# A row-by-row fetch plan of its own for each graph convolution: one tile of 32 in the second, one of 48 in the third

### What does this kernel compute?

```python
def rgcn_conv(x, src, dst, etype, W, root, bias):
    xw = jnp.einsum('nd,rdo->rno', x, W)
    seg = etype * n + dst
    counts = jax.ops.segment_sum(jnp.ones(src.shape), seg, num_segments=r * n)
    norm = 1.0 / jnp.maximum(counts[seg], 1.0)
    msg = xw[etype, src] * norm[:, None]
    agg = jax.ops.segment_sum(msg, dst, num_segments=n)
    return agg + x @ root + bias
...
res = x @ res_w + res_b
h = res + relu(rgcn_conv(x, src, dst, edge_type, W1, root1, b1))
h = res + relu(rgcn_conv(h, src, dst, edge_type, W2, root2, b2))   # the second convolution
h = res + relu(rgcn_conv(h, src, dst, edge_type, W3, root3, b3))
```

### What does the change do?

The plan of the row-by-row fetch becomes a record for each layer. The first convolution has none, as now; the third keeps its spell of 12 groups with 6 and 5 rows a step; the second gets a spell of 8 groups (one tile of 32) with 8 rows a step on each queue, so 25 such tiles in the place of 16. Where GpSimd leaves out its tile, where the copy of `far` stands and how the step loops are unrolled follow from the spell.

```diff
+ByRows = namedtuple("ByRows", "spell sp act group start tiles")
+
+def by_rows(spell, sp, act, groups):
+    group = spell - SLOTS
+    assert spell % SLOTS == 0 and spell * (sp + act) >= P and max(sp, act) <= FAR_CELLS // 2
+    return ByRows(spell, sp, act, group, group + 1, groups // spell - 1)
...
-    SPELL = 12
-    FAR_GROUP = SPELL - SLOTS
-    FAR_START = FAR_GROUP + 1
-    FAR_TILES = GROUPS // SPELL - 1
     FAR_SLOTS = (0,)
-    FAR_SP, FAR_ACT = 6, 5
+    PLANS = (None, by_rows(8, 8, 8, GROUPS), by_rows(12, 6, 5, GROUPS))
...
-            far_body = FAR_GROUP // SLOTS
-            for i in range(SPELL // SLOTS):
+            turns = plan.spell // SLOTS
+            for i in range(turns):
                 body(i)
-            with pool.Fori(1, FAR_TILES) as m:
-                for b in range(SPELL // SLOTS):
-                    body(m * (SPELL // SLOTS) + b, FAR_SLOTS if b == far_body else ())
+            with pool.Fori(1, plan.tiles) as m:
+                for b in range(turns):
+                    body(m * turns + b, FAR_SLOTS if b == turns - 1 else ())
...
+            plan = PLANS[layer]
+            pace_sp = (plan.spell, -(-16 // plan.spell), 1) if plan and plan.sp else (SLOTS, LEAD)
+            pace_pe = (plan.spell, -(-16 // plan.spell), 1) if plan else (SLOTS, LEAD)
...
-                at, m = far_tile(s, k)
+                at, m = far_tile(plan, s, k)
-                cell, first_row, n = (0, at * FAR_SP, FAR_SP) if engine == SP else (
-                    FAR_CELLS // 2, SPELL * FAR_SP + at * FAR_ACT, FAR_ACT)
+                cell, first_row, n = (0, at * plan.sp, plan.sp) if engine == SP else (
+                    FAR_CELLS // 2, plan.spell * plan.sp + at * plan.act, plan.act)
...
-                        if not first and k == FAR_START and active(s, 0, GROUPS) and later(s, SPELL):
-                            m = s // SPELL if isinstance(s, int) else (s - k) // SPELL
+                        if plan and k == plan.start and active(s, 0, GROUPS) and later(s, plan.spell):
+                            m = s // plan.spell if isinstance(s, int) else (s - k) // plan.spell
                             act.wait_ge(far_landed, m * (P * 16))
                             nc.scalar.copy(rows[:, 0, :], far).then_inc(far_copied, 1)
```

More of the change, by code:

```diff
@@ L24 @@
+from collections import namedtuple
 from contextlib import ExitStack
@@ L38 @@
 WINDOW = 16
+FAR_CELLS = 16
 GROUP = 4
@@ L82, in build_gnn @@
     TILES = GROUPS * GROUP
-    SPELL = 12
-    FAR_GROUP = SPELL - SLOTS
-    FAR_START = FAR_GROUP + 1
-    FAR_TILES = GROUPS // SPELL - 1
     FAR_SLOTS = (0,)
-    FAR_SP, FAR_ACT = 6, 5
-    FAR_CELLS = 16
-    assert FAR_GROUP % SLOTS == 0 and (FAR_TILES * SPELL + FAR_GROUP + 1) * GROUP * P <= E
-    assert max(FAR_SP, FAR_ACT) <= FAR_CELLS // 2 and SPELL * FAR_SP + SPELL * FAR_ACT >= P
+    PLANS = (None, by_rows(8, 8, 8, GROUPS), by_rows(12, 6, 5, GROUPS))
+    assert len(PLANS) == LAYERS
+    assert all((f.tiles * f.spell + f.group + 1) * GROUP * P <= E for f in PLANS if f)
     BLOCKS = -(-(TILES + GROUP * SLOTS) // P)
@@ L770, in build_gnn, with gather_rows @@
         reset_flat = reset_tab.rearrange("t e -> (t e)")
-        def gather_rows(pool, table, reader_done, by_row=False):
+        def gather_rows(pool, table, reader_done, plan=None):
             def body(i, left_out=()):
@@ L785, in body @@
                                                     ).then_inc(row_landed[t], 16)
-            if not by_row:
+            if plan is None:
                 body(0)
@@ L791, in gather_rows @@
                 return
-            far_body = FAR_GROUP // SLOTS
-            for i in range(SPELL // SLOTS):
+            turns = plan.spell // SLOTS
+            for i in range(turns):
                 body(i)
-            with pool.Fori(1, FAR_TILES) as m:
-                for b in range(SPELL // SLOTS):
-                    body(m * (SPELL // SLOTS) + b, FAR_SLOTS if b == far_body else ())
-            for b in range(SPELL // SLOTS):
-                body(FAR_TILES * (SPELL // SLOTS) + b, FAR_SLOTS if b == far_body else ())
-            for i in range((FAR_TILES + 1) * (SPELL // SLOTS), GROUPS // SLOTS):
+            with pool.Fori(1, plan.tiles) as m:
+                for b in range(turns):
+                    body(m * turns + b, FAR_SLOTS if b == turns - 1 else ())
+            for b in range(turns):
+                body(plan.tiles * turns + b, FAR_SLOTS if b == turns - 1 else ())
+            for i in range((plan.tiles + 1) * turns, GROUPS // SLOTS):
                 body(i)
@@ L1212, in build_gnn, with far_tile @@
         far = take([P])
-        far_idx = take([FAR_TILES + 1, SPELL, FAR_CELLS], I32, 1, 16)
+        far_cells = take([max((f.tiles + 1) * f.spell for f in PLANS if f) * FAR_CELLS], I32, 1, 16)
         LEAD = 4
-        def far_tile(s, k):
-            at = (k + SPELL - FAR_START) % SPELL
+        def far_tile(far_plan, s, k):
+            at = (k + far_plan.spell - far_plan.start) % far_plan.spell
             if isinstance(s, int):
-                m = (s + SPELL - FAR_START) // SPELL
-                return at, m if 1 <= m <= FAR_TILES else None
-            return at, (s - k) // SPELL + (1 if k >= FAR_START else 0)
+                m = (s + far_plan.spell - far_plan.start) // far_plan.spell
+                return at, m if 1 <= m <= far_plan.tiles else None
+            return at, (s - k) // far_plan.spell + (1 if k >= far_plan.start else 0)
         def conv_sweep(layer, windows):
@@ L1233, in conv_sweep @@
             END = 13 if final else 12
+            plan = PLANS[layer]
+            far_idx = None if plan is None else far_cells[:, 0:(plan.tiles + 1) * plan.spell * FAR_CELLS].rearrange(
+                "p (m q r) -> p m q r", q=plan.spell, r=FAR_CELLS)
+            pace_sp = (plan.spell, -(-16 // plan.spell), 1) if plan and plan.sp else (SLOTS, LEAD)
+            pace_pe = (plan.spell, -(-16 // plan.spell), 1) if plan else (SLOTS, LEAD)
             def pair_base(engine, g):
@@ L1261, in far_rows @@
                     if isinstance(s, int) and at == 0 and m == 1:
-                        issuer.wait_ge(far_known, 64)
+                        issuer.wait_ge(far_known, 32 * sum(1 for share in (plan.sp, plan.act) if share))
                     _, nodes = nc.values_load_multi_w_load_instructions(
@@ L1271, in load_far_indices @@
             def load_far_indices(sp):
[L1273 to L1280, removed]
+                spell, tiles = plan.spell, plan.tiles
+                whole, here = tiles * spell * GROUP * P, plan.group * GROUP * P
+                for cell, at, n in ((0, here, plan.sp), (FAR_CELLS // 2, here + spell * plan.sp, plan.act)):
+                    if n:
+                        sp.dma_start(far_idx[:, 0:tiles, :, cell:cell + n],
+                                     src[0:whole].rearrange("(a m e) -> a m e", a=1, m=tiles)[:, :, at:at + spell * n]
+                                     .rearrange("a m (q r) -> a m q r", r=n)).then_inc(far_known, 16)
+                        sp.dma_start(far_idx[:, tiles, :, cell:cell + n],
+                                     src[whole + at:whole + at + spell * n].rearrange("(a q r) -> a q r", a=1, r=n)
+                                     ).then_inc(far_known, 16)
             with nc.Block() as block:
@@ L1284, in _ @@
                 def _(pool):
-                    gather_rows(pool, table, z_done, not first)
+                    gather_rows(pool, table, z_done, plan)
                     tables_rest(pool, windows)
@@ L1298, in step @@
                                              ).then_inc(side_landed[k], 16)
-                        if not first and active(s, 0, GROUPS):
+                        if plan and active(s, 0, GROUPS):
                             if isinstance(s, int) and s == 0:
                                 load_far_indices(sp)
-                            far_rows(sp, SP, s, k)
+                            if plan.sp:
+                                far_rows(sp, SP, s, k)
                         if first and paired(s, k, 2):
@@ L1324, in step @@
                                          h_rows[:, q, :]).then_inc(rows_stored[q], 16)
-                    run_steps(sp, step, GROUPS, END, *((SLOTS, LEAD) if first else (SPELL, 2, 1)))
+                    run_steps(sp, step, GROUPS, END, *pace_sp)
                     for q in range(2):
@@ L1344, in step @@
                             for t in range(GROUP):
-                                if first or slot or t not in FAR_SLOTS:
+                                if plan is None or slot or t not in FAR_SLOTS:
                                     rows_here(pe, j, slot, t)
                                 else:
-                                    u = (k - 3) % SPELL // SLOTS
-                                    m = j // SPELL if isinstance(j, int) else (s - k) // SPELL
-                                    if u == FAR_GROUP // SLOTS and later(m, 1):
```

(9 more changed lines are left out.)

### What does the profiler show before the change?

The page is one execution under the profiler, slowest core; times in us unless marked ns, Lnnn a source line. Parts: engine busy times, 40 slices in busy tenths (PEclk is TensorE's granted clock), DMA queues, the critical chain, the costliest instruction groups (busy, mean ns, idle before and its releaser), DMA issues. The chain is left out here.

```text
span 4344.3 us, 105650 instructions
## 1 busy us (share of the span) xinstructions
PE 3204.5 (74%) x18082; PEld 2634.9 (61%) x18082; DVE 2644.6 (61%) x10662; ACT 1467.3 (34%) x4120; POOL 3178.6 (73%) x3366
## 2 busy tenths in 40 slices
PE   5888888888667777777766776767676676767776
PEld 4665566665456666666655666666565565656665
DVE  5888778888766666666654444444443555555555
ACT  4776667666522222222221121111111111111111
POOL 5777777777377777777767777777776777777776
PEclk7878888888778888888877777777777767777777
DMA  6333333333222222222222222222221222222222
GB/s 171 99 98 97 95 98 99 98 95 98 57 71 69 69 69 70 69 69 70 68 56 60 61 60 60 61 60 60 60 61 53 67 67 67 67 67 67 67 67 60
DMA packets 345612, 323.36 MB, mean 74 GB/s; under 512 B 167017, under 2 KB 278581, under 8 KB 345526
## 3 DMA queue, kind: packets, MB, share of 16 engines
q0 software_dynamic: 105344, 215.71, 17.7%
q1 hardware_dynamic: 235220, 105.12, 9.2%
q10 hardware_dynamic: 4962, 1.61, 0.2%
HBM read 289.59 MB, written 32.45 MB: 74 GB/s over the span
## 5 line engine op out<-in xcount | busy, mean ns | idle before, releaser
L783 POOL DMA_INDIRECT rows<-h_tab,idx_stage x2461 | 2334.1, 948 | 800.5 <-issue 676.5
L1356 PE MATMUL bank<-arena,rows 128*128 128x128 f32 x4992 | 1122.7, 340 | 866.3 <-DMA rows<-h_tab,idx_stage 809.4
L1356 PEld LDWEIGHTS bank<-arena,rows 128*128 128x128 f32 x4992 | 811.9, 221 | 1130.6 <-DMA rows<-h_tab,idx_stage 978.0
L1378 PE MATMUL bank<-arena,w_all 128*128 128x128 f32 x4992 | 1002.2, 385 | 2.5 <-ACT arena L1425 2.5
L783 POOL DMA_INDIRECT rows<-q_tab,idx_stage x831 | 798.4, 961 | 259.3 <-issue 230.1
L1378 PEld LDWEIGHTS bank<-arena,w_all 128*128 128x128 f32 x4992 | 963.2, 296 | 6.1 <-ACT arena L1425 3.1
L814 ACT CAST idx_stage<-src_c 128x4 int32 (+1 forms) x832 | 158.9, 191 | 2363.5 <-PE bank L1356 2171.6
L1536 DVE TENSOR_TENSOR acc<-acc,bank 128x16 f32 x2496 | 431.2, 173 | 705.3 <-PE bank L1378 438.5
L1515 DVE TENSOR_SCALAR arena<-iota_row,arena 128x128 f32<-128x128 f32 x1664 | 490.3, 367 | 15.4
L1425 ACT COPY arena<-bank 128x512 f32<-128x512 f32 x624 | 361.4, 579 | 0.0
L916 PE MATMUL bank<-ident,rows 128*128 128x128 f32 x832 | 204.5, 322 | 154.0 <-DMA rows<-q_tab,idx_stage 134.8
(11 more groups left out here) (206 smaller groups left out, 3584.9 us busy)
## 6 DMA issues: line engine op xcount, KB each, us to landing
rows<-h_tab,idx_stage POOLq DMA_INDIRECT x2461
arena<-h_tab SPq DMA_DIRECT2D x2304, 0.5 KB
arena<-h_tab ACTq DMA_DIRECT2D x1792, 0.5 KB
arena<-reset_tab SPq DMA_DIRECT2D x104, 256.0 KB
h_tab<-arena SPq DMA_DIRECT2D x209, 64.0 KB, 2.1
p_ring<-p_tab SPq DMA_DIRECT2D x832, 12.0 KB
arena<-fac_tab SPq DMA_DIRECT2D x832, 0.8 KB
arena<-h_tab SPq DMA_DIRECT2D x208, 64.0 KB
```

The costliest lines, as they stand in the source:

```text
L783: pool.indirect_dma_start(rows[0:n, t, :], None, table, bass.IndirectOffsetOnAxis(ap=idx_stage[0:n, t:t + 1], axis=0)).then_inc(row_landed ...
L1356: last = nc.tensor.matmul(banks[c][:, t * P:(t + 1) * P], rows[:, slot * GROUP + t, :], onehot[:, c, t, :], start=(t == 0), stop=True, ski ...
L1378: last = nc.tensor.matmul(banks[4 + q][:, 0:2 * GROUP * WINDOW].rearrange("p (t n) -> p t n", n=WINDOW), w_here[:, r * P:(r + 1) * P], z_s ...
```

### How fast was the old version?

| | before |
|---|---|
| time, median of 3 runs | 4346.96 us |
| the profiled execution, its own time | 4345.97 us |
| its span in the trace | 4344.3 us |
| PE busy | 3204.5 us (74%) |
| PE weight loads busy | 2634.9 us (61%) |
| DVE busy | 2644.6 us (61%) |
| ACT busy | 1467.3 us (34%) |
| POOL busy | 3178.6 us (73%) |
| DMA engines, mean over the span | 74 GB/s |
| DMAs of one row, SyncE's queue | 2304 |
| DMAs of one row, ScalarE's queue | 1792 |

### Did it help?

The edit hardly moved the run time (-0.22%).

The changed kernel takes 4336.76 us (median of 10 runs, 4330.15 to 4343.99) against 4346.16 us before (10 runs, 4342.74 to 4354.27): a ratio of 0.9978, 95% interval 0.997 to 0.9986. It is faster by 9.4 us (0.2%), where 104 us slower was forecast. The profiled execution took 4339.12 us, with a span of 4337.4 us.

The account below looks back on a forecast made before the run. The prediction took SyncE's row issue and register loads to bound the second convolution: 25 x 43.2 + 40 = 1120 us, 104 us more than now, so 4450 us in all, range 4393 to 4490 us.

Parts of the forecast that it names:

- GpSimd sets the pace: Second convolution before the change: one gather every 1.25 us without a gap, 58.75 us a spell of 12, about 1016 us.
- the other side: Strongest case against: SyncE's blocks hold shrinking waits, GpSimd keeps the pace, nine gathers save 11 us, 4336 us; faster 0.06.
- SyncE's slack goes: Second convolution: SyncE issues 72 rows in 48.3 us, then idles about 8 us until the copy; that idle time disappears.
- the price of four more rows in two steps: SyncE, second convolution: four rows add 4 x 0.59 us to 8.4 us, so 10.8 us with a store.
- the sign: Whole kernel: slower, by 104 us, with a chance of 0.9; 0.04 the same, 0.06 faster.
- The 4.4 us a spell over GpSimd's pace: Second convolution, spell of 8: SyncE takes 43.2 us where GpSimd alone would need 38.75 us.
- issuing alone adds 1.56 us to 8.4, which is over 9.7: SyncE, second convolution: issue of four more rows alone exceeds the 9.7 us two steps would last at GpSimd's pace.
- just behind SyncE: ScalarE, second convolution: with three more rows a step it comes to about 40 us, against SyncE's 43.2 us.

### Why was the prediction wrong?

**Right: GpSimd sets the pace, and a gather left out is worth 1.25 us.** The forecast put GpSimd's own gain at 9 x 1.25 = 11 us, and named this as the other side. It is what came: the second convolution's 806 gathers last 1009.5 us where 815 had lasted 1019.1 us, and the kernel went from 4346.2 to 4336.8 us. So the main cause of the gain is that GpSimd, which still sets the pace, issues nine gathers fewer; it was shown from both sides. With the 25 gathers issued into a spare tile, and otherwise only one more turn of GpSimd's loop unrolled, the kernel took 4379.0 us; without any fetch by rows in that layer it took 4366.4 us, 20.4 us more than with 16 gathers left out and 29.7 us more than with 25. New loops or a new order have no share that these runs show.

**Right: SyncE's slack goes.** Before, SyncE waited 8.1 us for the copy of the single rows in each spell of 12 groups (the stretch in which GpSimd leaves out one tile). After, with spells of 8 groups, it hardly waits for one (0.6 us in all from 2350 to 3200 us), and its spell of 39.3 us is even a little longer than the 38.8 us that GpSimd needs.

**Wrong: the price of four more rows in two steps, and with it the sign.** The forecast took a row at 0.59 us: 0.39 us to issue and 0.2 us to load its node number, as the gap of 1.2 us between two batches of six was divided by six. So it put 4 x 0.2 = 0.8 us more of loads on two steps. That gap is the price of one load instruction, which brings all numbers of a step, and the price doesn't follow their count: in the trace after, a load of eight lasts 0.69 us (median) where a load of six had lasted 0.88 us. Rows follow each other every 0.41 us, and a load of eight puts 1.23 us between two rows where a load of six had put 1.42 us. So 16 rows took 7.34 us and not 8.2 us, two steps with their store about 9.8 us and not 10.8 us, a spell 39.3 us and not 43.2 us. The 4.4 us a spell over GpSimd's pace became 0.5 us. The trace before held what was needed to doubt the division: it has each load with its own time, and the load of one node number ahead of a store took 0.46 us on the same queue, half of what six took. That eight would take less than six stood in no row of it.

The test on this step: with the same eight numbers in two loads of four, the kernel took 4409.2 us. The extra load put 1.00 us between two rows that had been 0.41 us apart, the spell rose to 42.1 us, and GpSimd stood still up to 4.6 us at a time. Of the Trainium skill, the page "DMA: Bandwidth & Descriptors", section "Latency and other measured facts", puts the floor of a `tensor_load` at about 600 ns. The traces don't agree: the loads of four last 0.30 to 0.54 us, and those of one number 0.27 to 0.29 us on SyncE's queue in the first relational convolution of the kernel before (180 loads from 1300 to 2200 us). The run with two loads shows that the rest of the forecast's mechanism holds: once SyncE takes clearly longer than GpSimd, the layer goes by SyncE.

**Wrong in the issuing too, where a lead was put at nothing: "issuing alone adds 1.56 us to 8.4, which is over 9.7".** This was meant to rule out the gain with no load priced at all. The sum gives 9.96 us for two steps; the trace has 9.8, since the load of eight was shorter than that of six. And being over by a little costs nothing at once: ScalarE casts a group's indices ahead of GpSimd's gathers of that group, by about 12.6 us before and at the layer's start, and 24 x 0.5 = 12 us of lag were taken out of that lead, which was down to 0.8 us at the least near the layer's end. The forecast charged the whole excess of each spell and had no term for this lead. TensorE's waits for gathered rows fell from 230 to 99 us over 850 us of the layer, and only three gathers started late, by 1.2 us together. In the run with two loads the lead hid about 14 us, of 79.

How near the sign was can be estimated from these numbers. Had a load of eight lasted as long as one of six, two steps would have taken 8.4 + 4 x 0.41 = 10.0 us and a spell 40.2 us. Of the lag of 24 x 1.4 = 34 us the lead hides some 13, and against the nine gathers saved the kernel would have come out about 10 us slower than before. So the gain hangs on a load of eight being shorter than one of six, which is not explained, and on a lead that just sufficed.

**Nearly right: ScalarE.** The forecast had it just behind SyncE, at about 40 us a spell; the trace has 39.3 us, 0.8 us of it a wait for the last rows. It becomes the limit as soon as it has a little more to do. With the same plan in the third convolution, where ScalarE also waits 1.5 us for VectorE in every second step, two of its steps last 11.1 us, the spell 44.9 us, and the kernel 4460.3 us.

### What carries over to other kernels?

Before a gap between instructions is divided by the number of items that it serves, look up the instructions that lie in the gap, and the same gap with another number of items; one batch size can't tell a price for each item from a price for each batch, and here that made two steps 1 us too long. When work moves from the pacing engine to idle queues, write down each engine's time per period: the gain is whole until the first of them passes the pacing engine, and beyond that it is lost at the full rate. A queue that is over by a little can still pass if a buffer's lead is larger than the lag that gathers over the whole stage; here 12 us of lag met a lead of 12.6 us, so a longer layer would not have passed.

### What did the runs show of the hardware?

- A gather of 128 rows by GpSimd holds its queue for 0.94 us and is followed by 0.30 us of issue, 1.25 us in all, the same with half as many single-row DMAs again beside it: SyncE and ScalarE together issue 128 rows in 39.3 us after the change, against 128 in 58.5 us before, and the gather's time didn't move.
- Single-row DMAs of 512 bytes with the source's place in a register follow each other every 0.41 us on SyncE's queue.
- A register load that brings four, six and eight numbers put 1.00, 1.42 and 1.23 us between two such rows. The loads themselves took 0.47, 0.88 and 0.69 us (medians on SyncE's queue in the second convolution), and one of a single number 0.46 us; in the first relational convolution, which fetches no single rows, one number took 0.28 us. That six cost more than eight was not expected, and is not explained.
